# The weight strips of the build stage, stored by GpSimd in one transfer instead of by SyncE in two

## The chip, the cores and the metric

The kernel runs on one core of a Trainium2 chip. The metric is the device time of one execution in microseconds (us). Before the change it is 2205.42 us, the median of three runs (2199.48 to 2206.19).

## The reference, cut to what matters

The reference is a chain of four layers on 3125 nodes of 256 features and 50,000 weighted edges: a graph network with an edge-dependent part, a mixture of eight experts, a second graph network that uses the edge weights, and a second mixture. Only the graph side touches this change:

```python
# first graph network, three times:
msg = hw[row] * norm[:, None];  h = segment_sum(msg, col)      # counts of edges
x_dyn_agg = segment_sum(x_conv[dst] * ew[src], src)             # "dyn"
# second graph network, twice:
out = segment_sum(xw[src] * (dinv[src] * w * dinv[dst])[:, None], dst)   # edge weights
```

The kernel turns these sums into dense products. It builds a 3125 x 3125 matrix of edge counts, which stays on chip in bf16, and a 3125 x 3125 matrix of summed edge weights in float32, which is stored to DRAM (`g.weights`) and read back by the second graph network. It also gathers the weighted degrees and the sum called dyn.

## The kernel before, in words

The nodes are cut into T = 25 tiles of P = 125. A block is a pair of a source tile and a target tile, so there are 625 blocks. An earlier stage has sorted the edges into blocks, with at most 125 edges in each, and has left for each block its slots: the lanes of source and target, and the weight in three bf16 parts (`g.marks`).

The stage concerned is `build_blocks`. For each source tile s (a row of 25 blocks) it works through seven groups of 4, 4, 4, 4, 3, 3 and 3 blocks, 175 groups in all, numbered n. Every buffer of a group exists twice (R = 2), so group n shares its buffers with group n-2. The engines run their own programs in order, and semaphores tie them together:

- VectorE (`make`, L717): waits until the products of group n-2 are done (`blocks`), then makes the one-hot matrices (L723) and their weighted copies (L730).
- GpSimd (L752 to L762): waits for the same (L758), then copies the small degree columns of the group (L759).
- TensorE (`products`, L802): with the one-hot matrices and the degree columns (`degs_ready`) it runs the degree and transposed-count products (L812, L814). Before the products of counts and weights (L823, L826; they fill the bank `p_cw`) it waits until ScalarE has emptied that bank of group n-2 (`ev_c`, `ev_w`). Then it spreads the group before (L837).
- ScalarE (`evacuate`, L766): copies the transposed counts (L771), the counts (L774), and the weights (L778) out of PSUM. The last of these goes to `strip`, one of two buffers of 125 rows x 500 (or 375) float32. So before it ScalarE waits until the strip of group n-2 has landed in DRAM (L777).
- SyncE (L783 to L794): waits for the strip (`ev_w`, L787) and stores it in two transfers, rows 0 to 111 and rows 112 to 124 (`PARTS`, L789). Each adds 16 to the slot's semaphore `strip_out[r]`, so 32 stand for one stored strip. At the end it waits for all of them.

The first two rows stand outside the hardware loop, the next 22 run in pairs in a loop (`rows`), and the last stands alone. After the stage come a barrier, a check for overfull blocks, and the load of `g.h` (L85, called by `static_degrees`), whose memory the strips use.

The order in which GpSimd handles its queue matters below: today it has one wait and one short copy for each group.

Of the kernel before, what the change touches and what calls it, by code (L numbers as in the profile page):

```python
# [16 lines left out]
P = 125  # L17
T = N // P
# [60 lines left out]
PARTS = ((0, 112), (112, P))  # L79
# [482 lines left out]
GROUPS = [4, 4, 4, 4, 3, 3, 3]  # L562
BASES = [sum(GROUPS[:j]) for j in range(len(GROUPS))]
NG = len(GROUPS)
# [109 lines left out]
def build_blocks(nc, g):  # L674
# [3 lines left out]
    R = 2  # L678
    C = P + 1
    with stage(nc) as (ctx, sem):  # L680
# [7 lines left out]
        strip = g.h[:].rearrange("p t c -> p (t c)")[:, 0:R * 4 * P].rearrange("p (r u e) -> p r u e", r=R, u=4)  # L688
# [7 lines left out]
        ev_c, ev_w, ev_t = sem("ev_c"), sem("ev_w"), sem("ev_t")  # L696
        spread, dyn_read, pool_go = sem("spread"), sem("dyn_read"), sem("pool_go")
        strip_out = [sem(f"strip_out{r}") for r in range(R)]
# [3 lines left out]
        def rows(engine, body):  # L702

            body(0, 0, 0, True)
            body(1, 1, 0, False)
            with engine.Fori(1, T // 2) as i:
                body(i * 2, 0, i, False)
                body(i * 2 + 1, 1, i, False)
            body(T - 1, 0, T // 2, False)

        with nc.Block() as block:
            @block.vector
            def _(dve):
                V = nc.vector
                V.memset(zero[:], 0.0).then_inc(zeroed, 1)

                def make(s, v, j, fresh):  # L717
                    n, r, k = s * NG + j, (v * NG + j) % R, GROUPS[j]
                    if not fresh:
                        dve.wait_ge(blocks, n - R + 1)  # L720
                    two = [P, 2 * k, C // 2, 2]
                    ids = marks(s, j)[:, 0:4 * k].rearrange("p (q z) -> p q z", z=2)
                    V.tensor_tensor(hot[:, r, 0:2 * k * C].rearrange("p (q h z) -> p q h z", q=2 * k, z=2),  # L723
                                    ids[:, :, None, :].to_broadcast(two),
                                    g.iota[:P, 0:C].rearrange("p (h z) -> p h z", z=2)[:, None].to_broadcast(two),
                                    ALU.is_equal).then_inc(hot_ready, 1)
                    dve.wait_ge(hot_ready, n + 1)
                    three = [P, 3, k, C // 2, 2]
                    w = marks(s, j)[:, 4 * k:10 * k].rearrange("p (a u z) -> p a u z", a=3, z=2)
                    V.tensor_tensor(hot[:, r, 2 * k * C:5 * k * C].rearrange("p (a u h z) -> p a u h z", a=3, u=k, z=2),  # L730
                                    hot[:, r, k * C:2 * k * C].rearrange("p (a u h z) -> p a u h z", a=1, u=k,
                                                                         z=2).to_broadcast(three),
                                    w[:, :, :, None, :].to_broadcast(three), ALU.mult).then_inc(weighted, 1)

                def read_dyn(s, count):
                    dve.wait_ge(spread, count * NG)
                    V.tensor_reduce(g.dyn[:, bass.ds(s, 1), :].rearrange("p a k -> p (a k)"),
                                    p_dyn[:P, 0:3 * C0].rearrange("p (k c) -> p c k", k=3), AX.X,
                                    ALU.add).then_inc(dyn_read, 1)

                def row(s, v, i, first):
                    for j in range(NG):
                        make(s, v, j, first and j < R)
                        if j == 1 and not first:
                            read_dyn(s - 1, s)

                rows(dve, row)
                read_dyn(T - 1, T)
                dve.wait_ge(blocks, T * NG)
                V.tensor_copy(g.deg[:].rearrange("p t k -> p (t k)"), p_deg[:P, 0:T * 4])  # L750

            @block.gpsimd  # L752
            def _(pool):
                def row(s, v, i, first):
                    for j in range(NG):
                        n, r, k = s * NG + j, (v * NG + j) % R, GROUPS[j]
                        if not (first and j < R):
                            pool.wait_ge(blocks, n - R + 1)  # L758
                        nc.gpsimd.tensor_copy(degs[:, r, 0:k, :], marks(s, j)[:, 4 * k:12 * k].rearrange(  # L759
                            "p (f u z) -> p u f z", f=4, z=2)[:, :, :, 0]).then_inc(degs_ready, 1)  # L760

                rows(pool, row)  # L762

            @block.scalar
            def _(act):
                def evacuate(s, v, i, j, fresh):  # L766
                    n, r, k, lo = s * NG + j, (v * NG + j) % R, GROUPS[j], BASES[j] * P
                    act.wait_ge(counted, n + 1)
                    if not fresh:
                        act.wait_ge(spread, n - R + 1)  # L770
                    nc.scalar.copy(turned[:, r, 0:k, :].rearrange("p u e -> p (u e)"),  # L771
                                   p_t[r][:P, 0:k * C]).then_inc(ev_t, 1)
                    act.wait_ge(blocks, n + 1)
                    nc.scalar.copy(g.counts[:, bass.ds(s, 1), lo:lo + k * P].rearrange("p a (u e) -> p (a u) e", e=P),  # L774
                                   p_cw[r][:, 0:k, 0:P]).then_inc(ev_c, 1)
                    if not fresh:
                        act.wait_ge(strip_out[r], (i * NG + (v * NG + j) // R) * 32)  # L777
                    nc.scalar.copy(strip[:, r, 0:k, :], p_cw[r][:, 0:k, C:C + P]).then_inc(ev_w, 1)  # L778

                rows(act, lambda s, v, i, first: [evacuate(s, v, i, j, first and j < R) for j in range(NG)])  # L780

            @block.sync
            def _(sp):  # L783
                def row(s, v, i, first):
                    for j in range(NG):
                        n, r, k, lo = s * NG + j, (v * NG + j) % R, GROUPS[j], BASES[j] * P
                        sp.wait_ge(ev_w, n + 1)  # L787
                        for p0, p1 in PARTS:
                            sp.dma_start(g.weights[bass.ds(s * P + p0, p1 - p0), lo:lo + k * P],  # L789
                                         strip[p0:p1, r, 0:k, :].rearrange("p u e -> p (u e)")).then_inc(strip_out[r], 16)  # L790

                rows(sp, row)
                for r in range(R):
                    sp.wait_ge(strip_out[r], (T * NG + 1 - r) // R * 32)  # L794

            @block.tensor
            def _(pe):
# [1731 lines left out]
def program(nc, g):  # L2529
# [8 lines left out]
    with ExitStack() as whole:  # L2538
# [9 lines left out]
        with ExitStack() as graph:  # L2548
            g.xparts = keep(graph, "xparts", [P, T, 3, C0], BF16)
            with ExitStack() as build:  # L2550
                g.marks = keep(build, "marks", [P, NB * FOLD], BF16)
                scratch = Scratch(g.marks)
                g.slot_ids, g.slot_deg = scratch([P, 2, NB], F32), scratch([P, NB, 4], BF16)
                with ExitStack() as ctx:
                    g.x_in = keep(ctx, "x_in", [P, T, D], F32)
                    sort_edges(nc, g)
                g.room = graph.enter_context(nc.sbuf_tensor(unique("counts"), [P, T * N + 3], BF16, side="right"))
                g.counts = g.room[:, 0:T * N].rearrange("p (t n) -> p t n", n=N)
                build_blocks(nc, g)
                further_rounds(nc, g)  # L2560
            g.parts, g.own = (g.xparts, keep(graph, "parts", [P, T, 3, C0], BF16)), keep(graph, "own", [P, T, C0], F32)
            g.w_static, g.b_static = keep(graph, "w_static", [C0, 3, C0], F32), keep(graph, "b_static", [P, 3, C0], F32)
            g.dinv_s = keep(graph, "dinv_s", [P, T], F32)
            static_degrees(nc, g)
            static_messages(nc, g)
            for i in range(3):
                add_high_counts(nc, g, i)
                static_sums(nc, g, i)
# [36 lines left out]
```

## Time and profile before

| what | us |
|---|---|
| median of three runs | 2205.42 |
| the profiled execution | 2204.2 |
| its span, first to last instruction | 2202.5 |
| build stage, first instruction to the end of ScalarE's last strip copy | 149.07 to 440.00 |
| TensorE busy over the whole span | 1735.7 (79%) |
| VectorE, ScalarE, GpSimd busy over the whole span | 931.7, 487.9, 342.5 |

Times are of one core. A busy share over the whole span mixes stages with different limits; the build stage is about 13% of it and is read alone. In the tables by stretch, PEclk is the granted TensorE clock as a share of its upper level (1.00 is 2.4 GHz, 0.50 is 1.2 GHz) and the DMA share is the mean busy share of the core's 16 DMA engines; it can exceed 1 where packets of one engine overlap. In the timeline an "SPq" line is SyncE's queue issuing transfers, and a bracket is the idle time ahead of an instruction and what ended it.

### The profile page before, as it was taken

Reading aid. Unit: us, or ns where it says so; the run is one execution under the profiler, and the core shown is the slowest. Engines: PE = TensorE matmul, PEld = TensorE weight load, DVE = VectorE, ACT = ScalarE, POOL = GpSimd, SP = SyncE. Lnnn points to the kernel's source line nnn. Section 1 sums busy time; section 2 is a strip of 40 time slices with the busy share of each in tenths; the row PEclk is TensorE's granted clock in tenths of the full one; section 3 lists DMA queues with packets and bytes.
Section 4 is the critical chain, followed back from the end, with each engine's and each line's share of the span. In section 5 each row is a group of like instructions: output and inputs, shape, how many; then the busy total and the mean of one; then the engine's idle time right before and its main releaser. Section 6 shows DMA issues by size and latency. Waiting matters only on the chain. (4 is left out here: it accounts for less than half of the span.)

```text
span 2202.5 us, 30930 instructions
## 1 busy us (share of the span) xinstructions
PE 1735.7 (79%) x10467; PEld 1238.4 (56%) x10467; DVE 931.7 (42%) x1970; ACT 487.9 (22%) x1117; POOL 342.5 (16%) x434
## 2 busy tenths in 40 slices
PE   3459999959886760799946999999999815699991
PEld 3459999949886560466622444555444315466660
DVE  8988999847652340244434000010100156333334
ACT  3127888801100110111112000000000011122220
POOL 0102333200000005011110000000100000355550
PEclk7569999959998865899977999999999955799995
DMA  3104444410215102433228553444655243122226
GB/s 91 37 26 128 138 138 141 139 23 1 77 55 100 33 1 74 136 107 108 61 53 218 146 151 86 113 123 112 179 148 146 55 137 98 33 57 60 57 53 175
DMA packets 128281, 209.94 MB, mean 95 GB/s; under 512 B 36043, under 2 KB 105023, under 8 KB 127794
## 3 DMA queue, kind: packets, MB, share of 16 engines
q1 hardware_dynamic: 95546, 176.43, 29.6%
q0 software_dynamic: 27376, 26.54, 4.3%
q10 hardware_dynamic: 5250, 5.54, 0.9%
q8 instruction: 65, 1.06, 0.2%
q14 instruction: 44, 0.36, 0.1%
HBM read 140.68 MB, written 70.75 MB: 96 GB/s over the span
## 5 line engine op out<-in xcount | busy, mean ns | idle before, releaser
L1944 PE MATMUL bank_w<-strips_w,room_w 125*128 125x500 f32 (+1 forms) x700 | 268.9, 546 | 22.1 <-DVE room_w L1998 20.1
L1944 PE MATMUL bank_w<-strips_w,later_w 125*128 125x500 f32 (+1 forms) x700 | 264.1, 539 | 3.2 <-DVE aggT_w L2005 1.6
L1944 PEld LDWEIGHTS bank_w<-strips_w,room_w 125*128 125x128 f32 x700 | 128.4, 193 | 164.7 <-issue 144.1
L1944 PEld LDWEIGHTS bank_w<-strips_w,later_w 125*128 125x128 f32 x700 | 126.3, 191 | 141.4 <-issue 139.5
L730 DVE TENSOR_TENSOR hot_b<-hot_b,marks 125x1512 bf16<-125x1512 bf16 (+1 forms) x175 | 151.0, 863 | 23.1 <-DVE hot_b L723 0.6
L823 PE MATMUL p_cw<-hot_b 125*125 125x252 bf16 x625 | 152.8, 280 | 8.8 <-ACT h L778 2.9
L826 PE MATMUL p_cw<-hot_b 125*125 125x126 bf16 x1250 | 151.7, 221 | 0.0
L826 PEld LDWEIGHTS p_cw<-hot_b 125*125 125x125 bf16 x1250 | 146.6, 140 | 0.0
L759 POOL COPY degs_now<-marks 125x16 bf16 (+3 forms) x175 | 89.6, 512 | 277.3 <-PE p_cw L826 197.8
L1027 PE MATMUL p_agg<-xparts,counts 125*125 125x192 bf16 x1250 | 111.1, 251 | 14.2 <-PEq L63 14.2
L1027 PEld LDWEIGHTS p_agg<-xparts,counts 125*125 125x125 bf16 x1250 | 109.4, 141 | 14.6 <-issue 14.6
L1675 PE MATMUL p_hid_f<-xT_f,w_f 128*128 128x500 f32 x256 | 110.9, 593 | 4.2 <-DMA w_f<-in_L_ffn_w_dram 4.2
L1686 PE MATMUL p_out_f<-w_f,hid_f 128*125 128x256 f32 x512 | 112.6, 381 | 0.8 <-ACT hid_f L1702 0.8
L723 DVE TENSOR_TENSOR hot_b<-marks,iota 125x1008 bf16<-125x1008 bf16 (+1 forms) x175 | 109.4, 625 | 5.8 <-PE p_cw L826 4.3
L2365 PE MATMUL p_up_v<-w_all,xT_v 128*125 x232 | 111.2, 602 | 0.7 <-DVE xT_v L2430 0.6
L2387 PE MATMUL p_y_v<-w_all,hidT_v 128*125 x464 | 109.9, 380 | 1.8 <-ACT hidT_v L2417 1.8
L2417 ACT ACTIVATE hidT_v<-p_h_v,b_v 128x125 f32<-128x125 f32 x232 | 66.0, 367 | 186.3 <-PE p_h_v L2376 186.3
L1686 PEld LDWEIGHTS p_out_f<-w_f,hid_f 128*125 128x125 f32 x512 | 95.5, 188 | 16.5 <-ACT hid_f L1702 1.6
L244 PE MATMUL bank_a<-value_a,place_a 125*125 125x125 bf16 x450 | 49.8, 303 | 65.9 <-DVE place_a L330 65.9
L1832 POOL TENSOR_TENSOR strips_w<-strips_w,ident 125x125 f32<-125x125 f32 x50 | 22.4, 448 | 503.7 <-DMA strips_w<-weights_dram 503.7
L774 ACT CAST counts<-p_cw 125x500 f32 (+3 forms) x175 | 94.2, 538 | 23.1 <-PE p_cw L826 21.9
L778 ACT COPY h<-p_cw 125x500 f32<-125x500 f32 (+1 forms) x175 | 93.7, 535 | 18.1 <-DMA weights_dram<-h 16.1
(396 smaller groups left out, 2670.9 us busy)
## 6 DMA issues: line engine op xcount, KB each, us to landing
strips_w<-weights_dram SPq DMA_DIRECT2D x50, 875.0 KB
strips_w<-weights_dram SPq DMA_DIRECT2D x50, 492.2 KB
weights_dram<-h SPq DMA_DIRECT2D x100, 218.8 KB
w_f<-in_L_ffn_w_dram SPq DMA_DIRECT2D x16, 1024.0 KB
weights_dram<-h SPq DMA_DIRECT2D x75, 164.1 KB
w_all<-in_L_ffn_W_dram SPq DMA_DIRECT2D x16, 512.0 KB
y_u<-results_dram SPq DMA_DIRECT2D x10, 560.0 KB
strips_w<-weights_dram SPq DMA_DIRECT2D x50, 101.6 KB
```

The lines of the kernel that those rows point to most:

```text
L723: V.tensor_tensor(hot[:, r, 0:2 * k * C].rearrange("p (q h z) -> p q h z", q=2 * k, z=2), ids[:, :, None, :].to_broadcast(two), g.iota[:P, ...
L730: V.tensor_tensor(hot[:, r, 2 * k * C:5 * k * C].rearrange("p (a u h z) -> p a u h z", a=3, u=k, z=2), hot[:, r, k * C:2 * k * C].rearrang ...
L774: nc.scalar.copy(g.counts[:, bass.ds(s, 1), lo:lo + k * P].rearrange("p a (u e) -> p (a u) e", e=P), p_cw[r][:, 0:k, 0:P]).then_inc(ev_c, 1)
L778: nc.scalar.copy(strip[:, r, 0:k, :], p_cw[r][:, 0:k, C:C + P]).then_inc(ev_w, 1)
L823: nc.tensor.matmul(p_cw[r][:, u, 0:2 * C], source, now[:, 1:3, u, :], start=True, stop=False, skip_group_check=True)
L826: mm = nc.tensor.matmul(p_cw[r][:, u, C:2 * C], source, now[:, f, u, :], start=False, stop=f == 4, skip_group_check=True)
L1027: mm = nc.tensor.matmul(p_agg[b][0:P, 0:3 * C0], g.counts[:, s, d * P:(d + 1) * P], now[:, s, :, :].rearrange("p k c -> p (k c)"), start=( ...
L1675: mm = nc.tensor.matmul(p_hid[n % 3][:, 0:CP], w1[:, k, f, m * 128:(m + 1) * 128], xT[:, k, f, :], start=(f == 0), stop=(f == F - 1))
L1686: mm = nc.tensor.matmul(p_out[n % 2][0:P, 0:D], hid[:, k, m, u * P:(u + 1) * P], w2[:, k, m, :], start=(m == 0), stop=(m == M1 - 1))
L1944: mm = nc.tensor.matmul(bank[2 * c + f][:, 0:k * P], rows[:, s, f * 128:(f + 1) * 128], strips[:, n % RING, lo:lo + k * P], start=(s == 0) ...
L2365: mm = nc.tensor.matmul(p_up[b][0:P, :], xT[:, b, f, :], g.w1_all[:, bass.ds(e, 1), f, :].rearrange("p a o -> p (a o)"), start=(f == 0), s ...
L2387: mm = nc.tensor.matmul(p_y[b][0:P, 0:D], hidT[:, b, m, :], w, start=(m == 0), stop=(m == M2 - 1))
```

## The change

SyncE's program in this stage is removed. GpSimd gets a function `store`, which waits for the strip of a group and stores all its 125 rows in one transfer. It is called after GpSimd's copy for group n and stores group n-2. For j < 2 that is a group of the row before. After the last row the two strips left are stored, and GpSimd takes over the final wait. The semaphore counts go from 32 to 16 for each strip.

```diff
             @block.gpsimd
             def _(pool):
+                def store(s, v, j):
+                    n, r, k, lo = s * NG + j, (v * NG + j) % R, GROUPS[j], BASES[j] * P
+                    pool.wait_ge(ev_w, n + 1)
+                    pool.dma_start(g.weights[bass.ds(s * P, P), lo:lo + k * P],
+                                   strip[:, r, 0:k, :].rearrange("p u e -> p (u e)")).then_inc(strip_out[r], 16)
+
...
                             "p (f u z) -> p u f z", f=4, z=2)[:, :, :, 0]).then_inc(degs_ready, 1)
+                        if j >= R:
+                            store(s, v, j - R)
+                        elif not first:
+                            store(s - 1, 1 - v, NG + j - R)
 
                 rows(pool, row)
+                for j in range(NG - R, NG):
+                    store(T - 1, 0, j)
+                for r in range(R):
+                    pool.wait_ge(strip_out[r], (T * NG + 1 - r) // R * 16)
...
-                        act.wait_ge(strip_out[r], (i * NG + (v * NG + j) // R) * 32)
+                        act.wait_ge(strip_out[r], (i * NG + (v * NG + j) // R) * 16)
...
-            @block.sync
-            def _(sp):
-                def row(s, v, i, first):
-                    for j in range(NG):
-                        n, r, k, lo = s * NG + j, (v * NG + j) % R, GROUPS[j], BASES[j] * P
-                        sp.wait_ge(ev_w, n + 1)
-                        for p0, p1 in PARTS:
-                            sp.dma_start(g.weights[bass.ds(s * P + p0, p1 - p0), lo:lo + k * P],
-                                         strip[p0:p1, r, 0:k, :].rearrange("p u e -> p (u e)")).then_inc(strip_out[r], 16)
-
-                rows(sp, row)
-                for r in range(R):
-                    sp.wait_ge(strip_out[r], (T * NG + 1 - r) // R * 32)
```

## Rows read from the trace of the kernel before

**Rows 1.** Busy time by stretch of the build stage; the first line names the columns.

```profile
core 0: us, PE busy (x) PEld busy (x) DVE busy (x) ACT busy (x) POOL busy (x), PEclk, DMA share, GB/s
225.00:275.00 50.00, 48.77 (x661) 47.80 (x662) 45.34 (x67) 43.78 (x93) 15.24 (x30) 1.00 0.46 138
375.00:425.00 50.00, 48.86 (x667) 47.87 (x666) 45.33 (x67) 43.81 (x93) 15.69 (x31) 1.00 0.46 140
```

**Rows 2.** Waits, 148 to 446: waiter, releaser; us in total, times, longest.

```profile
POOL degs_now L759 <- PE p_cw L826: 197.8, 173, 3.5
...
ACT h L778 <- DMA weights_dram<-h: 16.1, 31, 2.0
...
PE p_cw L823 <- ACT h L778: 2.9, 2, 1.5
```

**Rows 3.** Timeline, 299.9 to 303.1: start, us, engine, line, operation, tiles, idle before.

```profile
299.94 0.58 ACT L778 COPY h<-p_cw 125x500 f32<-125x500 f32 x1
...
300.68 11.56 SPq L789 DMA_DIRECT2D weights_dram<-h  x15
...
302.23 0.68 DVE L723 TENSOR_TENSOR hot_b<-marks,iota 125x1008 bf16<-125x1008 bf16 x1
302.23 0.74 POOL L759 COPY degs_now<-marks 125x16 bf16 x1 [0.77 <-PE p_cw L826]
...
303.04 0.47 ACT L778 COPY h<-p_cw 125x375 f32<-125x375 f32 x1 [0.39 <-DMA weights_dram<-h]
```

**Rows 4.** Groups of instructions by form, build stage: strip copies; busy us, mean ns.

```profile
L778 ACT COPY h<-p_cw 125x500 f32<-125x500 f32 x100 | 58.1, 581 | 3.5 <-DMA weights_dram<-h 3.2
...
L778 ACT COPY h<-p_cw 125x375 f32<-125x375 f32 x75 | 35.6, 474 | 14.6 <-DMA weights_dram<-h 12.9
```

**Rows 5.** GpSimd's copies, line L759: duration ns min/median/max.

```profile
L759 POOL COPY degs_now<-marks x175: 198/577/805, 149.1 to 435.9; 125x16 bf16 x88, 125x12 bf16 x66, 125x16 bf16<-125x16 bf16 x12, 125x12 bf16<-125x12 bf16 x9
```

**Rows 6.** DMA issues: count, KB each, median us from issue to landing.

```profile
results_dram<-zero_s POOLq DMA_DIRECT2D x1, 3125.0 KB, 28.3
...
dinv_row<-dinv_dram ACTq DMA_DIRECT2D x1, 1562.5 KB, 16.0
...
placed_dram<-rows_r,scatter_at_r POOLq DMA_INDIRECT x25, 3.7
```

**Rows 7.** GpSimd issuing transfers, timeline: start, us, idle before.

```profile
560.14 1.95 POOL L982 DMA_DIRECT2D placed_dram<-zero_s  x1 [0.32 <-POOL zero_s L976]
...
635.27 1.64 POOL L982 DMA_DIRECT2D results_dram<-zero_s  x1 [0.30 <-POOL zero_s L976]
...
833.57 1.19 POOL L1506 DMA_INDIRECT placed_dram<-rows_r,scatter_at_r  x1 [0.30 <-issue]
```

**Rows 8.** By stretch: one GpSimd store (640 to 664), loads by SyncE (4 to 14).

```profile
640.00:660.00 20.00, 20.00 (x245) 20.00 (x244) 8.39 (x30) 0.00 (x0) 0.00 (x0) 1.00 0.32 132
...
662.00:664.00 2.00, 2.00 (x27) 2.00 (x26) 0.84 (x3) 0.00 (x0) 0.00 (x0) 1.00 0.11 44
...
4.00:14.00 10.00, 1.83 (x8) 1.35 (x9) 6.73 (x14) 2.07 (x3) 1.21 (x7) 1.00 0.98 242
```

**Rows 9.** Timeline, both ends of the build stage.

```profile
149.07 0.81 POOL L759 COPY degs_now<-marks 125x16 bf16<-125x16 bf16 x2 [79.42 <-POOLq L63]
...
439.53 0.47 ACT L778 COPY h<-p_cw 125x375 f32<-125x375 f32 x1 [0.30 <-DMA weights_dram<-h]
...
447.68 3.04 SPq L85 DMA_DIRECT2D h<-xn_dram  x2
```

**Rows 10.** TensorE at its lower clock: two stretches, two evacuations of the first.

```profile
149.00:157.00 8.00, 7.48 (x57) 7.27 (x58) 6.42 (x9) 3.32 (x7) 2.25 (x4) 0.51 0.11 32
...
1820.00:1890.00 70.00, 38.80 (x205) 37.50 (x205) 41.41 (x110) 9.09 (x17) 1.30 (x1) 0.52 0.20 62
...
152.82 0.58 ACT L774 CAST counts<-p_cw 125x500 bf16<-125x500 f32 x1 [1.23 <-PE p_cw L826]
...
155.35 0.58 ACT L774 CAST counts<-p_cw 125x500 bf16<-125x500 f32 x1 [1.00 <-PE p_cw L826]
```

## The prediction

> **What bounds the kernel now.** I read four views: busy time by stretch, the waits of the build stage, its timeline, and the issues and landings of transfers over the whole trace. In full swing TensorE is busy 48.8 of 50 us at its full clock, VectorE 45.3, ScalarE 43.8 and GpSimd 15 [rows 1]. So TensorE sets the pace there. The stage runs from 149.07 to 440.00 [rows 9]: 290.9 us for 175 groups, 1.66 us a group.
>
> The strips' way to DRAM is the close second. ScalarE waited for a strip's landing 31 times, 16.1 us in all, and TensorE for a strip copy only twice, 2.9 us [rows 2]. One such wait can be followed: the strip copy of a group ends at 299.94 + 0.58 = 300.52, SyncE issues at 300.68, and the copy into the same buffer two groups later starts at 303.04, held by the landing [rows 3]. So the way from "strip full" to "strip free" takes 2.52 us. The buffer's whole circle is this plus one copy, 0.53 us (0.581 for 100 groups, 0.474 for 75) [rows 4]: 3.05 us for two groups, 1.53 us a group, just below TensorE's 1.66. The reader should see how thin that cover is: a store may be slower by 2 x (1.66 - 1.53) = 0.26 us, and beyond this each microsecond costs half a microsecond a group, 87.5 us over the stage.
>
> **What goes.** SyncE's 350 issues vanish and save nothing: they lay on a queue with nothing else to do. What can go with them is at most ScalarE's 16.1 us of waiting, nearly all covered by TensorE.
>
> **What "two groups late" is.** GpSimd's copy for group n is released by the products of group n-2, as in the 173 waits of [rows 2]. The store of n-2 stands right behind it and waits for the strip copy of n-2, which comes after these products. So the store is issued as soon as its strip is full; the lateness in program order is none in time. New is what queues behind that wait: GpSimd's copy for n+1, and behind it TensorE's degree products of n+1. That chain (issue 1.22, gap 0.30, copy 0.5, the products, two evacuations, then the next store) runs over three groups, with each link near or under 1.5 us; it is not the longest.
>
> **The cost of one store from GpSimd.** The trace has no store of 125 rows x 2000 B from GpSimd, so its price is bounded by the nearest rows.
> - Issue. Two direct stores occupied GpSimd 1.95 and 1.64 us [rows 7], for 1000 and 625 rows (125 partitions with 8 rows of 4128 B each, and with 5 of 5120 B). That is 0.83 ns a row; brought down to 125 rows it gives 1.22 us, and the scatters of 125 rows took 1.19. I take 1.22. GpSimd starts some 0.3 us after what it waits for [rows 7].
> - Data. The big store from GpSimd moved 132 GB/s with a DMA share of 0.32, where SyncE's loads, cut in parts of 112 and 13 rows, moved 242 GB/s at 0.98 [rows 8]. 0.32 is about five engines of sixteen, and a transfer of 1562.5 KB on ScalarE's queue, also whole, took 16.0 us [rows 6], some 100 GB/s. So I read it as the price of 125 rows in one piece. A strip averages (4 x 250 + 3 x 187.5)/7 = 223 KB, 1.69 us at 132 GB/s.
> - Landing. The big store's data ended near 662.7 (88 KB in the window from 662) and it landed at 635.27 + 28.3 = 663.6: 0.9 us [rows 6 to 8].
>
> From issue to landing the parts give 1.22 + 1.69 + 0.9 = 3.8 us as the lower end. Measured totals carry more: the scatters of 129 KB took 3.7 us [rows 6], with the 94 KB that are missing 3.7 + 0.71 = 4.4; the big store less its surplus (2977 KB at 132 GB/s, and 0.42 of issue) gives 28.3 - 22.55 - 0.42 = 5.3, the upper end. I take 4.4, as the scatter is nearest in size and rows.
>
> **VectorE's hold on GpSimd.** GpSimd's copy takes 198 ns at best and 577 at the median [rows 5]; the one of 302.23 began with VectorE's L723 and ended 0.06 us after it [rows 3]. So beside these VectorE instructions GpSimd stands still. VectorE fills 45 of 50 us with them now, and would still fill over half of a longer group. I add the copy's own surplus, 577 - 198 = 0.38 us, once to each issue. Its ends are 0 and 0.95 (the longest such instruction, also the cap if one hold is met).
>
> The Trainium skill (SBUF — State Buffer, "SBUF: two separate sides") says the same more sharply: a transfer issued by GpSimd has its descriptors written by GpSimd's cores, which are locked out while a VectorE instruction holds the shared port pair, and 620 ns alone became about 3100 ns. The copies of [rows 5] agree with the lock; for an issue no row here shows it. By that figure, as an estimate, the hold would be 2.5 us and the time near 2204 + 175 x 4.83 - 291 = 2760 us.
>
> **The sum.** Two circles compete.
> - Buffer: strip copy 0.53 + start 0.31 + 4.4 + hold 0.38 = 5.62 us for two groups, 2.81 a group.
> - GpSimd's own queue, in each group: gap 0.30 + copy 0.51 + gap 0.30 + issue 1.22 + hold 0.38 = 2.71. Without the hold 2.33.
>
> TensorE would stand idle about 1.2 us in each group. Whether its clock is then granted in full I can't tell: in the stretch 1820 to 1890, where it waits for nearly half the time, it was 0.52 [rows 10]. At that level a four-block group took 155.35 - 152.82 = 2.53 us [rows 10], about 2.26 on average by blocks: still under 2.81, so I add nothing. If the stores were faster, this would be the next floor.
>
> 175 x 2.81 = 492, less 290.9 is +201 us; the last store lands some 2 us later, ahead of the barrier. No later stage changes. 2204.2 + 203 = 2407 us; the profiled execution is 1.2 us under the median. I forecast 2405, own range 2345 to 2460 (2.45 to 3.1 us a group).
>
> **Rivals.**
> - *VectorE holds GpSimd for a whole long instruction at each issue* (0.95 us). GpSimd's queue is then the bound: 2.33 + 0.95 = 3.28 a group, 574 - 291 + 2 = +285: 2489 us. For it: the copies show the hold. Against: VectorE has more gaps once the group is longer.
> - *The store spreads over all engines and meets no hold.* At 242 GB/s the data takes 0.92 us: the buffer's circle is (0.84 + 3.64)/2 = 2.24, GpSimd's queue 2.33 decides: +119, 2323 us. Against: the share of 0.32 in [rows 8]. On the width the Trainium skill (DMA: Bandwidth & Descriptors, "Why a DMA increments its semaphore by 16 and not by 1") has both: the engines are as many as divide the rows evenly, five for 125, but some direct copies from GpSimd were seen on sixteen. The share of 0.32 agrees with five, for a store with repeats; a plain one is not in the trace.
> - *Not slower.* The store lands within 2 x 1.66 - 0.84 = 2.48 us of its issue and GpSimd's queue stays below 1.66. Then TensorE sets the pace as now, and at most its 2.9 us behind strips are won: 2201 us. It decides from 2.48 us on. Against: the median scatter takes 3.7, and issue, gaps and the shortest copy alone make 0.30 + 0.20 + 0.30 + 1.22 = 2.02.
>
> **How the numbers follow.** Forecast 0.55, hold 0.2, all engines 0.17, not slower 0.05, more than one hold (over 2520) 0.03. The range goes from 2310, just below the all-engines case, to 2510, just above the one with the long hold; with the tails of each it leaves out some 2 in 10. A measurement tells about 0.3% (6.6 us) from no change. The not-slower case would gain less than that, so it is "same" but for 0.01; with 0.01 more for what I don't see: faster 0.02, same 0.04, slower 0.94.
>
> **What would show it.** The stage should take some 490 us. ScalarE's wait for a landing should be the largest true wait of the stage, on most of 175 strips and about 1 us each, with TensorE waiting for the strip copies behind it. GpSimd's issues should show 1.2 to 1.6 us, landings 4 to 5 us, the DMA rate falls from 138 to about 80 GB/s. If issues last over 2 us the hold was undersized; if landings come in under 3.7, the width was wrong; if TensorE is busy throughout at the lower clock, that is the bound. A stage still near 291 us makes the whole prediction wrong.

## The result, and the profile after

The changed kernel takes 2265.53 us (median of four runs), the kernel before 2203.54 us in the same comparison: a ratio of 1.028, 95% interval 1.0259 to 1.0300. It is slower by 62 us, where 203 had been forecast, and outside the range of 2310 to 2510. The profiled execution is 2266.0 us, its span 2264.4.

Busy time by stretch of the build stage, with the columns of [rows 1]:

```profile
core 0: us, PE busy (x) PEld busy (x) DVE busy (x) ACT busy (x) POOL busy (x), PEclk, DMA share, GB/s
225.00:275.00 50.00, 43.95 (x566) 41.05 (x567) 39.33 (x57) 36.55 (x80) 24.85 (x52) 1.00 0.44 119
375.00:425.00 50.00, 42.26 (x524) 39.40 (x522) 37.55 (x54) 34.20 (x75) 22.85 (x50) 0.97 0.41 109
```

In the same stretches TensorE was busy 48.8 us before. It now waits for 6 to 8 us of 50, and every engine but GpSimd does less in the same time. The clock stays near its upper level: the lower one that the prediction feared in passing did not come.

The waits of the stage, beside [rows 2]:

```profile
POOL weights_dram L757 <- ACT h L792: 153.7, 124, 2.4
ACT h L792 <- DMA weights_dram<-h: 93.4, 125, 3.3
DVE hot_b L723 <- PE p_cw L826: 31.1, 64, 2.2
...
PE p_deg L812 <- POOL degs_now L765: 9.6, 11, 0.9
...
PE p_cw L823 <- ACT h L792: 1.0, 2, 0.6
```

ScalarE's wait for landings has grown from 16.1 us (31 times) to 93.4 us (125 times). TensorE waits little for GpSimd's degree copies (9.6 us). Its direct wait for strip copies is 1.0 us: ScalarE's other two evacuations of a group queue behind the held strip copy, and the wait reaches TensorE by many smaller ways.

One turn of one buffer in the timeline, beside [rows 3]:

```profile
301.51 0.47 ACT L792 COPY h<-p_cw 125x375 f32<-125x375 f32 x1 [1.11 <-DMA weights_dram<-h]
...
302.65 0.53 POOL L757 DMA_DIRECT2D weights_dram<-h  x1 [1.59 <-ACT h L792]
303.17 0.21 POOL L765 COPY degs_now<-marks 125x16 bf16 x1
...
305.21 0.58 ACT L792 COPY h<-p_cw 125x500 f32<-125x500 f32 x1 [1.04 <-DMA weights_dram<-h]
```

The strip copy ends at 301.98, GpSimd issues 0.67 us later, and the next copy into that buffer starts 2.56 us after the issue. Turned through all 175 groups, the starts and ends of the trace give means of 0.54 (copy), 0.65 (to the issue) and 2.70 us (issue to the next copy): 3.89 us for two groups, 1.945 a group. The mean distance from one strip copy to the next is 1.945 us; in the kernel before it was 1.645. This sum closes whatever holds the copy, as its last term ends where the next copy starts: in the kernel before it is 0.54 + 0.16 + 2.59 = 3.29, stretched by TensorE's pace, and the landing ended ScalarE's wait in 31 groups only. What shows the cause is the landing itself. In 155 of the 173 groups of the changed kernel the copy starts within 0.1 us of the landing that frees its buffer, mostly 0.02 us after it. With the mean landing (2.63 us after the issue) in place of the last term the sum is 3.82, 1.91 a group. So the stage now runs at the pace of the buffer's circle.

Issue and landing of GpSimd's stores (ns and us, min/median/max; then KB and median us by size), beside [rows 6, 7]:

```profile
L757 POOL DMA_DIRECT2D weights_dram<-h x175: 532/532/799, 154.7 to 493.0; - x175
...
DMA to landing us min/median/max: 2.4/2.7/4.3
...
weights_dram<-h POOLq DMA_DIRECT2D x100, 244.1 KB, 2.7
...
weights_dram<-h POOLq DMA_DIRECT2D x75, 183.1 KB, 2.4
```

An issue takes 0.53 us, not 1.22 to 1.6, and a store lands after 2.4 us (183 KB) or 2.7 us (244 KB) at the median, not 4 to 5.

The end of the stage, beside [rows 9]:

```profile
492.22 0.50 ACT L792 COPY h<-p_cw 125x375 f32<-125x375 f32 x1
...
493.02 0.53 POOL L757 DMA_DIRECT2D weights_dram<-h  x1 [0.60 <-ACT h L792]
...
505.95 4.02 SPq L85 DMA_DIRECT2D h<-xn_dram  x2
```

From the last strip copy's end to the load of the next stage it is 505.95 - 492.72 = 13.2 us, before 447.68 - 440.00 = 7.7. GpSimd's program of the stage now ends in a drain instruction, which begins at 495.6, after the last landing (495.4), and lasts 5.20 us. In the kernel before, this stage has none over 0.8 us.

The bill of the profiled executions: the groups 174 x (1.945 - 1.645) = 52.2 us, the end 5.5, the first strip 0.5, together 58.2 of the 61.9 us by which the span grew. The other 3.6 us lie behind the stage, in code that did not change. From the load to the end of the span it was 1754.8 us before and 1758.5 after, and in six of the runs below between 1750.9 and 1756.0, so this part looks like scatter.

### The profile page after: what moved, and what is told of

Its sections match the earlier page's. It is cut to its first block and busy times, and to the rows that moved or that the text cites. A ratio compares the mean times of both kernels' runs of the same rounds, so it can differ in the third digit from the quotient of the medians.

```text
span 2264.4 us, 30316 instructions
## 1 busy us (share of the span) xinstructions
PE 1752.2 (77%) x10467; PEld 1239.5 (55%) x10467; DVE 937.4 (41%) x1970; ACT 484.2 (21%) x1117; POOL 416.2 (18%) x609
## 5 line engine op out<-in xcount | busy, mean ns | idle before, releaser
L757 POOL DMA_DIRECT2D weights_dram<-h x175 | 93.4, 534 | 176.1 <-ACT h L792 153.7
L792 ACT COPY h<-p_cw 125x500 f32<-125x500 f32 (+1 forms) x175 | 93.9, 536 | 93.4 <-DMA weights_dram<-h 93.4
L812 PE MATMUL p_deg<-degs_now,hot_b 125*125 125x4 bf16 x625 | 85.5, 175 | 31.9 <-DVE hot_b L723 14.0
L812 PEld LDWEIGHTS p_deg<-degs_now,hot_b 125*125 125x125 bf16 x625 | 79.4, 140 | 45.1 <-DVE hot_b L723 17.6
```

The lines of the kernel that those rows point to most:

```text
L812: nc.tensor.matmul(p_deg[:P, d * 4:d * 4 + 4], now[:, 1, u, 0:P], degs[:, r, u, :], start=False, stop=True, skip_group_check=True)
```

## The experiments

The time of the kernel before differs a little from chip to chip (2197.76 us for the first four runs, 2205.02 for the others), so ratios are taken on the same chip. The edits are shown in short form, not as the full code.

**Five strip buffers, GpSimd stores.** The wait for landings is pushed out of the way; GpSimd's order stays.

```diff
-  strip: 2 buffers, slot r = n % 2
+  strip: 5 buffers (3 in g.h, 2 new), slot by SLOT[(row % 2) * NG + j]
+  SLOT = [0, 1, 2, 3, 4, 0, 1, 2, 3, 4, 0, 1, 2, 3]
```

> The changed kernel with five strip buffers in place of two (the slot of a group goes round so that a buffer comes back after four groups at the earliest); GpSimd still stores each strip whole, in the same place in its program. Theory A (the circle of the strip buffer sets the pace: copy 0.53, start 0.67, landing 2.4 to 2.7, two groups to a circle): the circle is spread over four groups or more, TensorE's 1.66 us a group decides again, and what is left over the kernel before is the end of the stage, some 5 to 6 us: 2210 us (2205 to 2220). Theory B (GpSimd's order sets the pace: the wait for the strip copy and the issue stand ahead of the next degree copy, for which TensorE waits): the strip buffers are beside the point, and the time stays at 2250 or above.

Measured: 2203.62 us against 2197.76, ratio 1.0024 (1.0012 to 1.0036), +5.9 us. Theory A foretold it, and theory B falls. ScalarE waits for no landing any more, and TensorE is back at its pace (columns as above):

```profile
225.00:275.00 50.00, 48.84 (x666) 47.72 (x665) 45.38 (x67) 43.17 (x94) 26.41 (x61) 1.00 0.51 138
275.00:325.00 50.00, 48.67 (x662) 47.41 (x661) 45.57 (x67) 43.16 (x93) 27.45 (x64) 1.00 0.51 138
```

GpSimd still waits for each strip copy ahead of the next degree copy, and that costs nothing to be seen. What is left is the end of the stage: from 437.80 (end of the last strip copy) to 451.18 (the load), 13.4 us, with a drain of 5.53 us. The like-for-like partner is the run with five buffers and SyncE further down, on the same chip: that run takes 6.7 us less, and its end of the stage is 5.4 us shorter (7.93 against 13.38).

**GpSimd without its hardware loop.** All addresses become constants.

```diff
-                rows(pool, row)
+                for s in range(T):
+                    row(s, s % 2, s // 2, s == 0)
```

> The changed kernel with GpSimd's 25 rows written out, without its hardware loop, so that the addresses of a store are constants. In the rows that stand outside the loop the store begins 0.30 us after the strip copy's end, within it 0.67. Theory A (buffer circle, two groups long): 0.37 / 2 x 154 groups = 28 us less, 2237 us (2230 to 2245). Theory B (a chain over three groups through GpSimd's queue): 0.37 / 3 x 154 = 19 us less, 2246. Theory C (landing alone, or TensorE's clock, sets the pace): no change, 2262 to 2266.

Measured: 2229.90 us, ratio 1.0146 (1.0128 to 1.0163), 32 us over the kernel before where the changed kernel has 62. The 30 us won are nearest to theory A's 28. The distance from strip copy to issue is now 0.30 us at the median:

```profile
301.73 0.53 POOL L757 DMA_DIRECT2D weights_dram<-h  x1 [0.48 <-ACT h L793]
302.25 0.54 POOL L765 COPY degs_now<-marks 125x16 bf16<-125x16 bf16 x1
303.34 0.53 POOL L757 DMA_DIRECT2D weights_dram<-h  x1 [0.54 <-ACT h L793]
```

The groups came 1.764 us apart. The copy took 0.53 us, the way to the issue 0.32 and the landing 2.63 on average, together 3.48, 1.74 a group; in 163 of 173 groups the copy started within 0.1 us of the landing. So the store started 0.33 us earlier on average than in the changed kernel, and the groups came 0.18 us closer: about half, as a circle of two groups wants. GpSimd's copies lost their address work too, but the run with five buffers shows that its order does not set the pace.

**One whole transfer from SyncE.** Half of the change: the strip in one piece, the queue as before.

```diff
-                        for p0, p1 in PARTS:
+                        for p0, p1 in ((0, P),):
...
-  waits of 32 for a strip
+  waits of 16 for a strip
```

> The kernel before with SyncE storing each strip in one transfer of 125 rows in place of two (112 and 13); the queue is unchanged. Theory A1 (a whole transfer of 125 rows from SyncE runs on five engines, 25 rows of 82 ns each, 2.05 us against some 1.0 now): the way from strip full to strip free goes from 2.52 to about 3.45, the circle to 3.98, 1.99 us a group: +58, 2260 us (2245 to 2275). Theory A2 (it spreads as well as the two did): 2203 us, within 0.3%.

Measured: 2325.54 us, ratio 1.0573 (1.0549 to 1.0597), +128 us, more than twice theory A1's price.

```profile
225.00:275.00 50.00, 37.08 (x470) 34.78 (x469) 33.37 (x49) 30.49 (x65) 12.60 (x23) 1.00 0.30 96
...
325.00:375.00 50.00, 39.59 (x448) 38.08 (x446) 31.83 (x45) 29.43 (x63) 12.21 (x21) 0.85 0.29 94
```

The DMA share of 0.30 is about five engines of sixteen. The packets of the trace say the same and more: from 225 to 425 us five or six are in flight for 82% of the time, never more than nine, and none for only 2%. In the changed kernel, in the same stretch, 13 or more are in flight for 36% of the time and none for 43%. So SyncE's whole strips run on about five engines, these are hardly ever idle, and each strip has to wait for the one before. That is what sets the distance of the groups, 2.334 us. The way from issue to the next copy has grown to 3.98 us on average, as a sign of it. The rate is nearly the same at a clock of 1.00 and of 0.85 (96 and 94 GB/s), so TensorE's clock does not set this pace. Theory A1 had the width right and the price wrong: it let each strip have its engines alone.

**Five strip buffers, SyncE in two parts.** The kernel before with the same relief; a candidate to beat it.

```diff
-  kernel before: strip 2 buffers
+  kernel before: strip 5 buffers, SLOT as above
```

> The kernel before (SyncE, two transfers) with five strip buffers in place of two. Theory A: ScalarE's 16.1 us of waits for landings go; most were covered by TensorE, so 1 to 5 us are won: 2200 us (2197 to 2203). Theory B (strip waits were covered wholly): no change, 2203 within 2 us.

Measured: 2196.94 us, ratio 0.9993 (0.9982 to 1.0003). A gain of up to 4 us can't be told from none. TensorE is busy 48.9 of 50 us here and was 48.8 in [rows 1], so all but at most some 4 us of ScalarE's 16.1 us of waiting in [rows 2] were covered. No version here beats the kernel before beyond doubt.

**The stores by themselves.** An added stage, five series of twelve stores of 250 KB, each waiting for its landing.

```diff
+  GpSimd: probe[...] <- src (125 x 500)           # VectorE idle
+  GpSimd: the same, VectorE: c = a * b, 125 x 1512 bf16, back to back
+  GpSimd: probe as 125 x 5 x 100 <- src[:, None, 0:100] repeated five times
+  SyncE:  probe[...] <- src, whole;   then in rows 0:112 and 112:125
```

> The changed kernel with an added stage behind the build of blocks, which stores 125 x 500 float32 (250 KB) to an extra tensor, each time waiting for the landing before the next: 12 times whole from GpSimd with VectorE idle; 12 times the same while VectorE runs bf16 products of 1512 elements back to back; 12 times from GpSimd in the form of the big zero stores (a source row repeated five times, 125 x 5 x 100); 12 times whole from SyncE; 12 times from SyncE in the two parts. The added stage's own time adds some 200 us. Theory A (a plain whole store from GpSimd runs on all engines, and VectorE does not hold it): issue to landing 2.7 us in the first two alike, within 0.1; the repeated form takes longer to issue and, on fewer engines, lands at 3.5 us or later; whole from SyncE about 3.5 to 4, in parts 2.2 to 2.5. Theory H (VectorE holds GpSimd while it issues): the second series is 0.4 to 1.0 us longer than the first.

Issue durations (ns, min/median/max) with first and last start, and the stretches of the five series:

```profile
L2577 SPq DMA_DIRECT2D probe_dram<-h x24: 308/346/393, 732.7 to 758.4; - x24
L2557 POOL DMA_DIRECT2D probe_dram<-h x12: 530/530/533, 503.0 to 535.9; - x12
L2561 POOL DMA_DIRECT2D probe_dram<-h x12: 530/530/530, 541.2 to 574.1; - x12
L2565 POOL DMA_DIRECT2D probe_dram<-h x12: 1637/1638/1718, 594.2 to 677.9; - x12
L2573 SPq DMA_DIRECT2D probe_dram<-h x12: 250/250/263, 685.4 to 728.8; - x12
```

```profile
503.00:536.00 33.00, 0.00 (x0) 0.00 (x0) 0.00 (x0) 0.00 (x0) 5.91 (x12) 0.50 0.32 83
541.00:574.00 33.00, 0.00 (x0) 0.00 (x0) 31.84 (x35) 0.00 (x0) 5.83 (x11) 0.50 0.32 83
594.00:678.00 84.00, 0.00 (x0) 0.00 (x0) 0.00 (x0) 0.00 (x0) 18.21 (x12) 0.50 0.19 33
```

First to last start over eleven turns: 2.99 us whole from GpSimd, alone and beside VectorE alike, although VectorE was busy 31.84 of 33 us. So this VectorE work does not hold an issue: theory H falls. In the changed kernel too most issues take 0.53 us, beside VectorE. The repeated form of the big zero stores takes 7.6 us and 1.64 us of issue for the same bytes; theory A had its direction, with a price far too low (3.5 or later). That form differs from the first in two ways, the repeated source and 625 pieces of 400 B in place of 125 of 2000 B, and no run parts the two. Whole from SyncE it is 3.95 us, in two parts 2.30 (25.7 less one second issue of some 0.35, over eleven).

**Two issues from GpSimd.** The other half of the change alone: GpSimd's queue, the two parts kept.

```diff
-                    pool.dma_start(g.weights[s*P : s*P+P, ...], strip[:, r, ...]) += 16
+                    for p0, p1 in PARTS:
+                        pool.dma_start(g.weights[s*P+p0 : s*P+p1, ...], strip[p0:p1, r, ...]) += 16
```

> The changed kernel with GpSimd storing each strip in the two parts of before (112 and 13 rows) in place of one; everything else as changed. Theory A (buffer circle): the second part is issued 0.53 us later, so the circle grows from 3.89 to about 4.4 us, 2.2 us a group: 0.27 x 175 = +47 over the changed kernel, about +108 over the kernel before, 2306 us (2285 to 2320). Theory W (the second issue lies beside the data of the first): as the changed kernel, 2260.

Measured: 2279.93 us, ratio 1.0345 (1.0329 to 1.0361), +75 us: between the two theories, and 14 over the changed kernel where A had said 47. The landings show why:

```profile
weights_dram<-h POOLq DMA_DIRECT2D x100, 218.8 KB, 2.4
weights_dram<-h POOLq DMA_DIRECT2D x75, 164.1 KB, 2.2
weights_dram<-h POOLq DMA_DIRECT2D x100, 25.4 KB, 2.2
weights_dram<-h POOLq DMA_DIRECT2D x75, 19.0 KB, 2.0
```

Both parts land sooner than a whole strip does (2.7 and 2.4), so most of the second issue's 0.53 us is given back: counted from the first issue, both parts have landed after 2.74 us on average, where the whole strip took 2.63. With the copy (0.53) and the way to the first issue (0.70) that is 3.97, 1.99 us a group, and the groups came 2.016 apart. The drain at the end took 8.07 us.

**The last two strips by SyncE.** A test of the drain.

```diff
-                for j in range(NG - R, NG):  store(T - 1, 0, j)        # GpSimd
+            SyncE: wait ev_w, store the last two strips whole, wait for all landings
```

> The changed kernel with the last two strips of the stage stored by SyncE, which also does the final wait; GpSimd stores the other 173. In the changed kernel GpSimd's program of this stage ends with a drain of 5.2 us after its last landing, which the barrier waits for. If the drain is a fixed time behind GpSimd's last work, it now starts some 2 to 4 us earlier and overlaps SyncE's landing: 2 to 4 us less than the changed kernel, ratio to the kernel before 1.026 to 1.027. If it is not the drain but the late last landing that counts: less than 1 us.

Measured: 2257.74 us, ratio 1.0242 (1.0228 to 1.0256); the changed kernel has 1.0280 (1.0259 to 1.0300). That is some 8 us less, more than the 2 to 4 expected; the two intervals just miss each other.

```profile
491.37 0.50 ACT L789 COPY h<-p_cw 125x375 f32<-125x375 f32 x1
...
501.65 3.29 SPq L85 DMA_DIRECT2D h<-xn_dram  x2
```

The end of the stage, 501.65 - 491.87 = 9.8 us, is 3.4 us shorter than in the changed kernel, as the drain theory says; the drain (5.61 us) now starts at 488.6 and is over while SyncE's stores land. The end is then about as long as in the run with one whole transfer from SyncE (10.0 us), where GpSimd stores nothing. Another 0.9 us lie in the groups, and the rest is not explained by the stage.

## Why the prediction was wrong, point by point

- **What bounds.** The circle of the strip buffer as the close second, and the sum copy + start + landing over two groups, held. Three runs that change it (the changed kernel, the one without the loop, the one with two issues) gave 1.91, 1.74 and 1.99 us by the sum and 1.945, 1.764 and 2.016 by the distance of the groups, and in each at least 155 of 173 copies began within 0.1 us of the landing. The run with five buffers, back at TensorE's pace, shows that nothing else in the groups costs anything to be seen.
- **What goes.** SyncE's issues saved nothing, as said, and the 16.1 us of waits were covered, but for some 4 us at most.
- **Two groups late is none in time, and the queue behind the wait is not the longest chain.** Held: with five buffers that order costs nothing to be seen.
- **The landing, taken as 4.4 us from issue.** This step failed: 2.63 measured on average (2.70 to the next copy). Issue 1.22 was 0.53, and the store was not confined to five engines: 13 or more packets are in flight for 36% of the time, and by the prediction's own sign landings under 3.7 us mean that the width was wrong. The rows I scaled from were unlike the store. The big zero stores repeat a source row and have 625 or 1000 pieces; from 640 to 660 us five or six of their packets are in flight nearly all the time, so five engines was a fair reading of that store. A store of that form by itself is slow in issue and data (1.64 and 7.6 us against 0.53 and 2.99), and the straight line of the issue through 625 and 1000 pieces did not reach down to 125. The scatters are indirect. The load on ScalarE's queue I misread: it has 128 rows, not 125, up to 16 of its packets are in flight at once, and the DMA share from 1164 to 1176 us is 1.03, as SyncE's loads ran beside it. So its 100 GB/s were no sign of five engines. I had noted the plain store as missing from the trace, and still took the share of 0.32 as the price of "125 rows in one piece". The lower bound of 3.8 us came from rows of another form, and so it excluded what then happened.
- **The hold of 0.38 us.** This step failed too: no hold was measured. GpSimd's copies wait for VectorE [rows 5]; an issue beside the same work does not.
- **The start of 0.31 us.** Too small: 0.65 on average, as the loop adds 0.37 us of address work behind the wait. This miss went the other way.
- **GpSimd's own queue as a bound of 2.71.** Failed with the issue's 1.22.
- **The end.** 2 us were set for the later landing; 5.5 were measured, most of it the drain, which the prediction did not have.

In sum: 0.53 + 0.31 + 4.4 + 0.38 = 5.62 us had been forecast where 0.54 + 0.65 + 2.70 = 3.89 was measured. For the groups that is +201 us against +52.7, 148 too much; the end was 3.5 too low, and 3.6 lie outside the stage. 148 - 3.5 - 3.6 = 141 is the miss, 203 against 62. Of the rivals, the store on all engines without a hold was the right picture (it had 0.17), but its price of 2323 still stood on the issue of 1.22.

On the width, the Trainium skill (DMA: Bandwidth & Descriptors, "Why a DMA increments its semaphore by 16 and not by 1") has both cases: engines that must divide the rows, so five for 125, and an exception for some direct copies from GpSimd. The first agrees with SyncE's whole strips (share 0.30, five or six packets in flight, 96 GB/s), the second with GpSimd's (share 0.44 with gaps between the strips, 13 or more packets in flight for 36% of the time, and 2.99 us against 3.95 for the same bytes).

On the hold, the Trainium skill (SBUF — State Buffer, "SBUF: two separate sides") has GpSimd's descriptors starve while VectorE runs an operation in a mode of two ports; an operation with two inputs from SBUF locks out only a GpSimd operation that reads SBUF. The traces agree: VectorE's operations here have two inputs, the copies, which read SBUF, are held (198 ns at best, 577 at the median), and the stores are not (2.99 us with and without VectorE). So the 3100 ns that the prediction quoted belong to another kind of VectorE work, which no run here tried.

## What to carry to other kernels

When a store into a ring of buffers moves to another queue, write down the buffer's circle (fill, wait to issue, issue to landing) and divide it by the number of buffers: here three kernels fit that sum to 0.04 us a group. Take the price of a transfer only from one of the same form and the same queue; where there is none, the lower bound has to stay open. More buffers take such a price off the path altogether (five gave back some 56 of 62 us), and the cost of the queue's end stays.

## What the runs showed of the hardware

- 125 rows in one piece: from SyncE about five engines (five or six packets in flight for 82% of the time), 96 GB/s in a row of strips; from GpSimd no such limit, 109 to 119 GB/s in the changed kernel and 138 with five buffers.
- A source row repeated five times, in 625 pieces of 400 B, cost GpSimd's store 7.6 us instead of the 2.99 of 125 pieces of 2000 B; which of the two differences costs is open.
- In a hardware loop GpSimd's transfer started 0.67 us after what it waited for, without the loop 0.30.
- A stage with GpSimd transfers ended in a drain: 5.2 to 5.6 us after 173 to 175 transfers, 8.07 after 350.
